# Receptance product at the end of the fourth tile, key product in the second, v' evicted ahead of the FFN passes, increments between first factors

## The chip, the cores and the metric

The kernel runs on 1 core of a Trainium2 chip. The metric is the device time of one execution in microseconds (us). Engines: TensorE (PE), VectorE (DVE), ScalarE (ACT), GpSimd (POOL), and SyncE (SP), which issues the DMAs.

## The reference

One layer over x of shape (16, 512, 128), 8 heads of width 128, chunks of 64 tokens:

```
xn = layernorm(x)
# linear attention with a softmax inside each chunk
q, k, v = xn @ Wq.T, xn @ Wk.T, xn @ Wv.T        # 8 heads of 128
g = sigmoid(xn @ Wg.T + bg)
q = rms_norm(q) * qk_gain;  k = rms_norm(k)
attn = softmax(mask(q k^T / sqrt(128)))          # within a chunk
y_in = attn @ v
kv = k^T v;  gamma = exp(sum(log g))             # per chunk
y_cross = q @ state;  state = state * gamma + kv # over the chunks
s = (y_in + y_cross) @ Wo.T
# feed-forward with token shift
xr = mu_r * xn + (1 - mu_r) * shift(xn);  xk likewise with mu_k
f = sigmoid(xr @ Wr.T) * (relu(xk @ Wk.T)^2 @ Wv.T)
out = x + s * silu(f)
```

## The kernel before

Work is cut into 64 tiles g of 128 tokens (two chunks): sequence s = g / 4, tile j = g % 4 of it. Weights are folded first: Wq and Wk of a head into one matrix (`a_hi`, `a_lo`), Wo and Wv into one (the v' columns of `w_hi`, `w_lo`). Products that need precision are three matmuls of split operands (hi x hi, hi x lo, lo x hi). Every engine runs its own program, written out by hand in one loop over g, and they meet at counting semaphores. In a slot g the following is worked on:

- A(g+2, 0..3): q and k of the tile after the next, of which only the squares are kept (`squares` on ScalarE, four passes a product, summed in `ssq`). `rms_stage` makes 1/rms of them (Ln, then Exp), R(g+2) transposes it, `rT_stage` evicts it, and SyncE spreads it through HBM over all partitions (`factors`, `spread`).
- P(s+1, h), `first_factor`: q-side factor of the next sequence, one product a head, evicted by ScalarE to `p_raw`; four in j=2 (h=0..3), four in j=3 (h=4..7). VectorE multiplies it with `spread` to `p_q`.
- scores(g) from `p_q`; on VectorE scaling into `own`, mask addition, maximum (`top`), subtraction of it (L990); exp on ScalarE (L789); sum, reciprocal and weights `att` on VectorE and GpSimd. turn(g-1) transposes `att` into the banks BK, `attT_stage` evicts it, attend(g-1) multiplies it with v'.
- B(g+1, 0..1): v' of the next tile, evicted by `v_stage` of ScalarE to `vp`.
- increment(g, half): state increment from `xn_hi`, `xn_lo` and the scaled v' (`v_scaled` on GpSimd, `v_hi` on ScalarE, `v_lo` on GpSimd); cross(g): the state's part of the output, from `p_dec`, made on GpSimd. VectorE adds increments to `state`.
- The feed-forward of the sequence and the preparation of the next share one PSUM bank, MI, in turn: r product (j=0), k product (end of j=0), transposed xn (j=1), v product (j=1), gate logits z (j=2), their sums (j=3). The sigmoids are made from abs, exp and Ln on ScalarE (`r_abs`, `r_exp`, `r_ln`; `f_abs`, `f_exp`, `f_ln`), a subtraction on VectorE (`r_log_stage`, `f_log_stage`) and exp.

A, B, P and R products take turns in two PSUM banks, PJ0 and PJ1, in the order of the table `order`, which `slot_jobs` writes; a product waits until the product two places before it has been evicted:

```
n = job[key]
need(pe, proj_read, n - 1)
return PJ[n % 2]
```

TensorE's program of a slot is: A 0, A 1, scores, turn, one MI product (r, transposed xn, z or gates), A 2, A 3, attend, cross, (v product in j=1), B 0, B 1, then in j=2 P 0, P 1, both increments, P 2, P 3, in j=3 P 4 to P 7, in j=0 both increments and the k product, in j=1 both increments, and R last.

Of the kernel before, what the change touches and what calls it, by code (L numbers as in the profile page):

```python
# [9 lines left out]
ACT = mybir.ActivationFunctionType  # L10
AX = mybir.AxisListType

P = 128
# [7 lines left out]
def build(nc, x, Wq, Wk, Wv, Wg, bg, Wo, gain, Wr, Wkf, Wvf, mu_r, mu_k, out):  # L21
    NSEQ, T, D = x.shape
    H = Wg.shape[0]
    DK = Wq.shape[0] // H
    NT = T // P
# [9 lines left out]
    def slot_jobs(g):  # L35
        s, j = divmod(g, NT)
        a = [("A", g + 2, k) for k in range(4)] if g + 2 < NG else []
        r = [("R", g + 2)] if g + 2 < NG else []
        b = [("B", g + 1, i) for i in range(2)] if g + 1 < NG else []
        p = [("P", s + 1, h) for h in range(H)] if s + 1 < NSEQ else []  # L40
        return a + b + {2: p[:HB], 3: p[HB:]}.get(j, []) + r

    order = [("A", g, k) for g in range(2) for k in range(4)]
    order += [("R", 0), ("R", 1)] + [("P", 0, h) for h in range(H)] + [("B", 0, 0), ("B", 0, 1)]
# [4 lines left out]
    with ExitStack() as ctx:  # L49
# [188 lines left out]
        def need(eng, s, n):  # L238
            if n > 0:
                eng.wait_ge(s, n)  # L240
# [72 lines left out]
        def _(pe):  # L313
# [22 lines left out]
            def A(g, k):  # L336
                if g < NG:
                    if k == 0 and g % NT == 0:
                        pe.wait_ge(xlo_ready, g // NT + 1)
                    project(("A", g, k), g, k)  # L340

            def B(g, i):
                if g < NG:
                    project(("B", g, i), g, 4 + i)
# [67 lines left out]
                    last.then_inc(gates_filled, 1)  # L412

            def r_stage(s):
                pe.wait_ge(xrk_ready, s + 1)
                pe.wait_ge(decay_ready, s + 1)
                for j in range(NT):
                    last = pe.matmul(MI[:, j * P:(j + 1) * P], xr[:, j * P:(j + 1) * P], small_wT[:, 0:D],
                                     start=True, stop=True)
                last.then_inc(r_filled, 1)  # L420

            def k_stage(s):
                pe.wait_ge(rlog_ready, s + 1)
                pe.matmul(MI[:, :], small_wT[:, D:2 * D], xk[:, :], start=True, stop=True).then_inc(k_filled, 1)
# [10 lines left out]
            def scores(g, half):  # L435
                s, j = divmod(g, NT)
                pe.wait_ge(pq_ready, 2 * g + half + 1)
                need(pe, lin_ready, g)
                for h in range(half * HB, (half + 1) * HB):
                    last = pe.matmul(SC[:, h * P:(h + 1) * P], p_q[g % 2][:, h, :],  # L440
                                     xT[s % 2][:, 1 + j * P:1 + (j + 1) * P], start=True, stop=True)
                last.then_inc(scores_filled, 1)
# [96 lines left out]
            pe.wait_ge(setup_read, 11)  # L539
            B(0, 0)  # L540
            B(0, 1)

            for g in range(NG):
                s, j = divmod(g, NT)
                A(g + 2, 0)
                A(g + 2, 1)
                scores(g, 0)
                scores(g, 1)
                turn(g - 1)
                if j == 0:  # L550
                    r_stage(s)
                if j == 1:
                    xT_stage(s + 1)
                if j == 2:
                    z_stage(s + 1)
                if j == 3:
                    gate_stage(s + 1)
                A(g + 2, 2)
                A(g + 2, 3)
                attend(g - 1)  # L560
                cross(g)
                if j == 1:
                    v_stage(s)
                B(g + 1, 0)
                B(g + 1, 1)
                if j == 2:
                    first_factor(s + 1, 0)
                    first_factor(s + 1, 1)
                if j == 3:
                    for h in range(HB, H):  # L570
                        first_factor(s + 1, h)
                increment(g, 0)
                increment(g, 1)
                if j == 0:
                    k_stage(s)
                if j == 2:
                    first_factor(s + 1, 2)
                    first_factor(s + 1, 3)
                R(g + 2)
            turn(NG - 1)  # L580
            attend(NG - 1)
# [3 lines left out]
        def _(act):  # L585
# [57 lines left out]
                                   MI[:, NT * H:3 * NT * H], ACT.Exp).then_inc(decay_ready, 1)  # L643

            def r_abs_stage(s):
                act.wait_ge(r_filled, s + 1)
                need(act, flog_ready, s)
                act.activation(l1p[:, :], MI[:, :], ACT.Abs).then_inc(rabs_done, 1)

            def r_exp_stage(s):  # L650
                act.wait_ge(rabs_done, s + 1)
# [117 lines left out]
            rstd_stage(1)  # L769
            v_stage(0, 0)  # L770
            v_stage(0, 1)

            for g in range(NG):
                s, j = divmod(g, NT)
                squares(g + 2, 0)
                if j == 1:
                    r_sig_stage(s)
                if j == 3:
                    f_sig_stage(s)
                squares(g + 2, 1)  # L780
                attT_stage(g - 1)
                if j == 1:
                    xT_stage(s + 1)
                v_hi_stage(g)
                squares(g + 2, 2)
                if j == 3:
                    decay_stage(s + 1)
                act.wait_ge(shifted_ready, g + 1)
                act.activation(own[g % 2][:, :, :], own[g % 2][:, :, :], ACT.Exp, scale=SCALE).then_inc(exp_ready, 1)  # L789
                squares(g + 2, 3)  # L790
                rms_stage(g + 2)
                if j == 0:
                    r_abs_stage(s)
                    r_exp_stage(s)
                if j == 1:
                    k_square_stage(s)
                if j == 2:
                    f_abs_stage(s)
                    f_exp_stage(s)
                if j == 0:  # L800
                    r_ln_stage(s)
                    if s == 0:
                        norm_stage(1)
                if j == 2:
                    f_ln_stage(s)
                    gate_log_stage(s + 1)
                    rstd_stage(s + 2)
                if j == 3:
                    norm_stage(s + 2)
                    xn_hi_stage(s + 1)  # L810
                v_stage(g + 1, 0)
                v_stage(g + 1, 1)
                if j == 2:
                    for h in range(HB):
                        first_factor(s + 1, h)
                if j == 3:
                    for h in range(HB, H):
                        first_factor(s + 1, h)
                if j == 0:
                    k_relu_stage(s)  # L820
                rT_stage(g + 2)
            attT_stage(NG - 1)

        @block.vector
        def _(dve):
# [149 lines left out]
            for g in range(NG):  # L975
# [15 lines left out]
                    .then_inc(shifted_ready, 1)  # L991
                dve.tensor_tensor(att[b][CH:P, :, 0:CH], SCh[CH:P, :, 0:CH], kr[CH:P, :, 0:CH], ALU.mult)\
                    .then_inc(lin_ready, 1)
                if g == 0:
                    shift_stage(1)
                if j == 1:
# [14 lines left out]
                if j == 0 and s > 0:  # L1011
                    y_stage(s - 1)
                pq_stage(g + 1)
                if j == 0:
                    r_log_stage(s)
                if j == 1:
                    ffn_stage(s)
                if j == 2:
# [127 lines left out]
```

## Time and profile before

| | |
|---|---|
| runs | 1044.31, 1045.78, 1046.75 us; median 1045.78 |
| profiled execution | 1046.2 us, of which the span from first to last instruction 1044.3 |
| mean granted TensorE clock | 0.996 |
| busy share of the span | TensorE 90%, ScalarE 75%, VectorE 68%, GpSimd 58% |
| DMA | 83.69 MB, queue q1 21.8% of 16 engines |

Busy shares are means over a loop whose four slots differ in work; what a slot is worth is read in its own timeline. The start of a matmul row is when it issued; its end is modelled, and matmuls overlap.

### The profile page before, as it was taken

The numbers are of one execution on the slowest core, as the hardware profiler recorded it, in microseconds if no ns is written. First come the engines' busy times: TensorE is split into PE (matmuls) and PEld (weight loads), VectorE is DVE, ScalarE is ACT, GpSimd is POOL, SyncE is SP. The second block draws the span as 40 slices with busy tenths as digits, with TensorE's granted clock in tenths as the row PEclk, the third lists the DMA queues.
The fourth block names the chain that finished last, engine by engine and source line by source line (L and its number), as shares of the span: only waits on it lengthen the run. The fifth ranks groups of instructions, "written<-read, shape, count | busy, mean of one in ns | idle before, by whom it ended". The sixth has DMA issues, their size and how long they took to land.

```text
span 1044.3 us, 18030 instructions
## 1 busy us (share of the span) xinstructions
PE 935.2 (90%) x5852; PEld 785.8 (75%) x5852; DVE 709.8 (68%) x1175; ACT 781.0 (75%) x3161; POOL 608.4 (58%) x505
## 2 busy tenths in 40 slices
PE   6898898998988989898998989989989988989986
PEld 5687777877867877787877877777777877878875
DVE  3576775857758576776758758577676757758575
ACT  5787777777777877867777777777868777777762
POOL 0375565747558375574746558475574756657374
PEclk9999999999999999999999999999999999999999
DMA  4221322221131221312213121221312212212220
GB/s 109 92 103 42 112 82 72 82 85 70 81 112 42 92 102 42 113 67 76 93 42 112 82 95 59 92 98 46 112 47 95 94 42 102 82 62 82 82 92 21
DMA packets 40989, 83.69 MB, mean 80 GB/s; under 512 B 3512, under 2 KB 32576, under 8 KB 32704
## 3 DMA queue, kind: packets, MB, share of 16 engines
q1 hardware_dynamic: 40896, 82.53, 21.8%
q8 instruction: 48, 0.79, 0.3%
q14 instruction: 45, 0.37, 0.1%
HBM read 77.80 MB, written 4.72 MB: 79 GB/s over the span
## 4 chain that ended last, share of the span: by engine, by line
PE 46%; ACT 28%; DVE 20%; issue 4%; POOL 1%; SPq 1%; DMA 0%; DVEq 0%; POOLq 0%
PE PJ L325 23%; PE SC L440 11%; ACT wqk_in L701 8%; DVE own L990 4%; ACT own L789 3%; DVE own L984 2%; DVE own L981 2%; DVE top L988 2%; DVE own L980 2%; PE BK L454 2%; ACT xn L606 2%; DVE p_q L930 2%; PE MI L431 2%; ACT p_raw L692 2%; ACT attT L732 2%
## 5 line engine op out<-in xcount | busy, mean ns | idle before, releaser
L701 ACT ACTIVATE wqk_in<-PJ 128x128 f32<-128x128 f32 x1008 | 265.5, 290 | 47.3 <-PE PJ L325 46.4
L1081 POOL TENSOR_TENSOR v_lo<-wv_in,v_hi 128x512 fp32r<-128x512 f32 x96 | 149.2, 1577 | 175.9 <-ACT v_hi L628 175.9
L1108 POOL TENSOR_TENSOR att<-own,inv_total 64x512 f32<-64x512 f32 x64 | 131.3, 2052 | 187.6 <-DVE inv_total L1007 186.4
L701 ACT ACTIVATION_READ_ACCUMULATOR wqk_in<-PJ 128x1 f32 x1008 | 222.2, 221 | 0.0
L325 PE MATMUL PJ<-w_hi,xT_hi 128*128 128x512 f32 x384 | 172.5, 449 | 19.5 <-ACT p_raw L692 12.6
L930 DVE TENSOR_TENSOR p_q<-p_raw,spread 128x512 f32<-128x512 f32 x128 | 109.4, 884 | 77.3 <-ACT p_raw L692 77.3
L980 DVE TENSOR_TENSOR own<-SC,spread 64x512 f32<-64x512 f32 x64 | 43.7, 682 | 171.1 <-PE SC L440 171.1
L325 PE MATMUL PJ<-w_hi,xT_lo 128*128 128x512 f32 x384 | 152.3, 397 | 0.0
L325 PE MATMUL PJ<-w_lo,xT_hi 128*128 128x512 f32 x384 | 152.1, 396 | 0.0
L468 PEld LDWEIGHTS OUT<-vp,attT 128*128 128x128 f32 x1024 | 125.5, 194 | 6.6 <-issue 1.1
L440 PEld LDWEIGHTS SC<-xT,p_q 128*128 128x128 f32 x1024 | 124.1, 192 | 5.8
L468 PE MATMUL OUT<-vp,attT 128*128 128x128 f32 x1024 | 126.4, 277 | 0.7 <-ACT attT L732 0.7
L440 PE MATMUL SC<-xT,p_q 128*128 128x128 f32 x1024 | 124.6, 275 | 0.0
L692 ACT ACTIVATE p_raw<-PJ 128x512 f32<-128x512 f32 x128 | 76.6, 599 | 52.4 <-PE PJ L325 45.9
L325 PEld LDWEIGHTS PJ<-w_hi,xT_hi 128*128 128x128 f32 x384 | 73.0, 190 | 56.5 <-ACT p_raw L692 18.3
L1068 POOL TENSOR_TENSOR wv_in<-vp,v_scale 128x512 f32<-128x512 f32 x96 | 100.6, 1068 | 24.1 <-ACT vp L724 21.7
L1097 POOL TENSOR_TENSOR wo_in<-p_q,q_decay 128x512 f32<-128x512 f32 x96 | 104.3, 1107 | 0.0
L732 ACT ACTIVATE attT<-BK 128x512 f32<-128x512 f32 x128 | 69.6, 595 | 42.8 <-PE BK L454 42.8
L724 ACT ACTIVATE vp<-PJ 128x512 f32<-128x512 f32 x128 | 70.4, 586 | 33.6 <-PE PJ L325 32.0
L480 PE MATMUL OUT<-woT,wo_in 128*128 128x128 f32 x768 | 93.6, 275 | 0.0
L480 PEld LDWEIGHTS OUT<-woT,wo_in 128*128 128x128 f32 x768 | 89.6, 192 | 0.0
L325 PEld LDWEIGHTS PJ<-w_hi,xT_lo 128*128 128x128 f32 x384 | 72.5, 189 | 17.1
(135 smaller groups left out, 1845.0 us busy)
## 6 DMA issues: line engine op xcount, KB each, us to landing
spread<-factors SPq DMA_DIRECT2D x64, 1024.0 KB, 4.6
xs<-in_x SPq DMA_DIRECT2D x16, 256.0 KB, 5.4
y<-in_x SPq DMA_DIRECT2D x16, 256.0 KB, 2.7
out<-y SPq DMA_DIRECT2D x16, 256.0 KB, 2.3
factors<-rT SPq DMA_DIRECT2D x64, 8.0 KB, 1.3
wqk_in<-in_Wq SPq DMA_DIRECT2D x1, 512.0 KB, 4.4
wqk_in<-in_Wk SPq DMA_DIRECT2D x1, 512.0 KB, 5.6
wo_in<-in_Wo SPq DMA_DIRECT2D x1, 512.0 KB, 4.8
```

The lines of the kernel that those rows point to most:

```text
L325: last = pe.matmul(pb[:, :], lhsT, rhs, start=(i == 0), stop=(i == len(hi_lo_pairs) - 1))
L440: last = pe.matmul(SC[:, h * P:(h + 1) * P], p_q[g % 2][:, h, :], xT[s % 2][:, 1 + j * P:1 + (j + 1) * P], start=True, stop=True)
L468: last = pe.matmul(OUT[:, j * P:(j + 1) * P], attT[g % 2][:, h, :], vp[g % 2][:, h * D:(h + 1) * D], start=(j == 0 and h == 0), stop=(h == ...
L480: last = pe.matmul(OUT[:, j * P:(j + 1) * P], p_dec[:, h, :], state[:, h, :], start=(h == 0), stop=False)
L692: act.activation(p_raw[s % 2][:, h, :], PJ[n % 2][:, :], ACT.Copy).then_inc(proj_read, 1)
L701: last = act.activation(junk[:, i, :], PJ[n % 2][:, i * D:(i + 1) * D], ACT.Square, accum_out=ssq[g % 2][:, k * HB + i:k * HB + i + 1])
L732: act.activation(attT[g % 2][:, half * HB:(half + 1) * HB, :], BK[half][:, :].rearrange("p (h t) -> p h t", h=HB), ACT.Copy)\
L930: dve.tensor_tensor(p_q[g % 2][:, hs, :], p_raw[s % 2][:, hs, j * P:(j + 1) * P], spread[g % 2][:, hs, :], ALU.mult).then_inc(pq_ready, 1)
L1068: pool.tensor_tensor(v_scaled[:, cs].rearrange("p (h d) -> p h d", h=HB), vp[g % 2][:, cs].rearrange("p (h d) -> p h d", h=HB), v_scale[:, ...
L1081: pool.tensor_tensor(v_lo[:, cs], v_scaled[:, cs], v_hi[:, cs].bitcast(F32), ALU.subtract)\
L1097: pool.tensor_tensor(p_dec[:, hs, :].rearrange("p h (a t) -> p (h a) t", a=2), p_q[b][:, hs, :].rearrange("p h (a t) -> p (h a) t", a=2), ...
L1108: pool.tensor_tensor(att[b][CH:P, :, CH:P], own[b][CH:P, :, :], over(inv_total[b][:, :], CH)[CH:P, :, :], ALU.mult).then_inc(att_b_ready, 1)
```

## The change

The r product of sequence s+1 moves from j=0 to the end of j=3 of sequence s (the first one in front of the loop), with its abs on ScalarE; its exp and Ln go between the squares of j=0. VectorE's `r_log_stage` moves from behind p_q to behind the linear part `lin`. The k product moves from the end of j=0 into j=1, behind A 1, and its relu and square behind the squares of A 1. P 4 and P 5 move in front of cross, with their evictions in front of `rms_stage`. In j=2 the increments stand between the first factors. v' is evicted in front of the passes that stood before it in j=0, j=1 and j=2; xn_hi moves to the end of j=3.

```diff
-        return a + b + {2: p[:HB], 3: p[HB:]}.get(j, []) + r
+        if j == 2:
+            return a + b + p[:HB] + r
+        if j == 3:
+            return a + p[HB:HB + 2] + b + p[HB + 2:] + r
+        return a + b + r
...
# TensorE, slot g
                 A(g + 2, 0)
                 A(g + 2, 1)
+                if j == 1:
+                    k_stage(s)
                 scores(g, 0)
                 scores(g, 1)
                 turn(g - 1)
-                if j == 0:
-                    r_stage(s)
...
                 attend(g - 1)
+                if j == 3:
+                    first_factor(s + 1, HB)
+                    first_factor(s + 1, HB + 1)
                 cross(g)
...
                 B(g + 1, 1)
                 if j == 2:
                     first_factor(s + 1, 0)
+                if j == 3:
+                    first_factor(s + 1, HB + 2)
+                    first_factor(s + 1, HB + 3)
+                    r_stage(s + 1)
+                increment(g, 0)
+                if j == 2:
                     first_factor(s + 1, 1)
-                if j == 3:
-                    for h in range(HB, H):
-                        first_factor(s + 1, h)
-                increment(g, 0)
-                increment(g, 1)
-                if j == 0:
-                    k_stage(s)
-                if j == 2:
                     first_factor(s + 1, 2)
                     first_factor(s + 1, 3)
+                increment(g, 1)
                 R(g + 2)
# ScalarE, slot g
                 squares(g + 2, 0)
+                if j == 0:
+                    r_exp_stage(s)
...
                 squares(g + 2, 1)
+                if j == 0:
+                    r_ln_stage(s)
+                if j == 1:
+                    k_relu_stage(s)
+                    k_square_stage(s)
                 attT_stage(g - 1)
...
                 squares(g + 2, 3)
+                if j == 3:
+                    first_factor(s + 1, HB)
+                    first_factor(s + 1, HB + 1)
                 rms_stage(g + 2)
-                if j == 0:
-                    r_abs_stage(s)
-                    r_exp_stage(s)
-                if j == 1:
-                    k_square_stage(s)
+                if g == 0:
+                    norm_stage(1)
                 if j == 2:
                     f_abs_stage(s)
                     f_exp_stage(s)
-                if j == 0:
-                    r_ln_stage(s)
-                    if s == 0:
-                        norm_stage(1)
-                if j == 2:
-                    f_ln_stage(s)
-                    gate_log_stage(s + 1)
-                    rstd_stage(s + 2)
                 if j == 3:
                     norm_stage(s + 2)
-                    xn_hi_stage(s + 1)
                 v_stage(g + 1, 0)
                 v_stage(g + 1, 1)
                 if j == 2:
-                    for h in range(HB):
-                        first_factor(s + 1, h)
+                    first_factor(s + 1, 0)
+                    f_ln_stage(s)
+                    gate_log_stage(s + 1)
+                    first_factor(s + 1, 1)
+                    first_factor(s + 1, 2)
+                    first_factor(s + 1, 3)
+                    rstd_stage(s + 2)
                 if j == 3:
-                    for h in range(HB, H):
-                        first_factor(s + 1, h)
-                if j == 0:
-                    k_relu_stage(s)
+                    first_factor(s + 1, HB + 2)
+                    first_factor(s + 1, HB + 3)
+                    r_abs_stage(s + 1)
                 rT_stage(g + 2)
+                if j == 3:
+                    xn_hi_stage(s + 1)
# VectorE, slot g
                     .then_inc(lin_ready, 1)
+                if j == 0:
+                    r_log_stage(s)
...
                 pq_stage(g + 1)
-                if j == 0:
-                    r_log_stage(s)
```

The order of instructions, at three places. TensorE, end of slot j=0 of the first sequence and start of j=1, before (into PJ: A products; into MI: the k product; `rms` is R; SC are the scores):

```order
L496 MATMUL BK1<-v_hi,xn_lo 128x512
L424 MATMUL MI<-xk,small_wT 128x512
L359 MATMUL PJ0<-ident,rms2 16x128
L325 MATMUL PJ1<-w_hi,xT_hi0 128x512
L325 MATMUL PJ1<-w_lo,xT_hi0 128x512
L325 MATMUL PJ1<-w_hi,xT_lo0 128x512
L325 MATMUL PJ0<-w_hi,xT_hi0 128x512
L325 MATMUL PJ0<-w_lo,xT_hi0 128x512
L325 MATMUL PJ0<-w_hi,xT_lo0 128x512
L440 MATMUL SC<-xT0,p_q1 128x128 x8
```

The same place of the change:

```order
L501 MATMUL BK1<-v_hi,xn_lo 128x512
L363 MATMUL PJ0<-ident,rms2 16x128
L329 MATMUL PJ1<-w_hi,xT_hi0 128x512
L329 MATMUL PJ1<-w_lo,xT_hi0 128x512
L329 MATMUL PJ1<-w_hi,xT_lo0 128x512
L329 MATMUL PJ0<-w_hi,xT_hi0 128x512
L329 MATMUL PJ0<-w_lo,xT_hi0 128x512
L329 MATMUL PJ0<-w_hi,xT_lo0 128x512
L429 MATMUL MI<-xk,small_wT 128x512
L445 MATMUL SC<-xT0,p_q1 128x128 x8
```

The k product has moved from in front of R to behind the two A products of the next slot, ahead of the scores.

ScalarE, slot j=2 of the first sequence from the FFN's abs on, before (`l1p` is the FFN's pass, `z_l1p` the gates', `vp` is v', `p_raw` the first factors):

```order
L674 ACTIVATE l1p<-ffn 128x512
L678 ACTIVATE l1p<-l1p 128x512
L682 ACTIVATE l1p<-l1p 128x512
L633 ACTIVATE z_l1p<-z_neg 128x32
L635 ACTIVATE z_l1p<-z_l1p 128x32
L597 ACTIVATE ln_var<-mean_var,eps 128x4
L599 ACTIVATE rstd<-ln_var 128x4
L724 ACTIVATE vp<-PJ 128x512 x2
L692 ACTIVATE p_raw<-PJ 128x512 x4
L718 ACTIVATE rT<-PJ 16x128
```

The same place of the change:

```order
L683 ACTIVATE l1p<-ffn 128x512
L687 ACTIVATE l1p<-l1p 128x512
L733 ACTIVATE vp<-PJ 128x512 x2
L701 ACTIVATE p_raw<-PJ 128x512
L691 ACTIVATE l1p<-l1p 128x512
L641 ACTIVATE z_l1p<-z_neg 128x32
L643 ACTIVATE z_l1p<-z_l1p 128x32
L701 ACTIVATE p_raw<-PJ 128x512 x3
L605 ACTIVATE ln_var<-mean_var,eps 128x4
L607 ACTIVATE rstd<-ln_var 128x4
L727 ACTIVATE rT<-PJ 16x128
```

v' has moved in front of the FFN's Ln, the two gate passes and the two of `rstd`, and Ln and the gate passes lie between the first two first factors.

ScalarE, from the norm in slot j=3 of the first sequence to v_hi in slot j=0 of the second, before:

```order
L606 ACTIVATE xn<-xs,minus_mean,rstd 128x128 x4
L620 ACTIVATE xn_hi<-xn 128x512
L724 ACTIVATE vp<-PJ 128x512 x2
L692 ACTIVATE p_raw<-PJ 128x512 x4
L718 ACTIVATE rT<-PJ 16x128
L701 ACTIVATE wqk_in,ssq<-PJ 128x128 x8
L732 ACTIVATE attT<-BK 128x512 x2
L628 ACTIVATE v_hi<-wv_in 128x512 x2
```

The same place of the change (`l1p` is here the receptance: abs, exp, Ln):

```order
L614 ACTIVATE xn<-xs,minus_mean,rstd 128x128 x4
L733 ACTIVATE vp<-PJ 128x512 x2
L701 ACTIVATE p_raw<-PJ 128x512 x2
L657 ACTIVATE l1p<-MI 128x512
L727 ACTIVATE rT<-PJ 16x128
L628 ACTIVATE xn_hi<-xn 128x512
L710 ACTIVATE wqk_in,ssq<-PJ 128x128 x4
L661 ACTIVATE l1p<-l1p 128x512
L710 ACTIVATE wqk_in,ssq<-PJ 128x128 x4
L665 ACTIVATE l1p<-l1p 128x512
L741 ACTIVATE attT<-BK 128x512 x2
L636 ACTIVATE v_hi<-wv_in 128x512 x2
```

Two first factors have left the end of j=3; r's abs stands ahead of rT, xn_hi behind it, and r's exp and Ln lie between the squares and attT.

## Rows read from the trace of the kernel before

**Rows 1.** The page, busy time by engine.
```profile
PE 935.2 (90%) x5852; PEld 785.8 (75%) x5852; DVE 709.8 (68%) x1175; ACT 781.0 (75%) x3161; POOL 608.4 (58%) x505
```

**Rows 2.** First and last k product; one period: busy PE, PEld, DVE, ACT, POOL, PEclk, DMA.
```profile
53.74 1.02 PE L424 MATMUL MI<-xk,small_wT 128*128 128x512 f32 x2
997.74 1.13 PE L424 MATMUL MI<-xk,small_wT 128*128 128x512 f32 x2 [1.60 <-DVE log_sig L877]
557.60:620.59 62.99, 57.45 (x362) 48.30 (x362) 43.76 (x73) 48.36 (x197) 37.67 (x32) 1.00 0.21 81
```

**Rows 3.** Waits of TensorE: us in total, times, longest.
```profile
PE PJ L325 <- ACT vp L724: 28.8, 30, 1.4
PE MI L424 <- DVE log_sig L877: 24.0, 15, 1.6
PE MI L431 <- ACT k_act L670: 16.8, 16, 1.3
PE PJ L325 <- ACT p_raw L692: 12.9, 31, 0.4
```

**Rows 4.** Timeline of TensorE, 562 to 626: start, us, line, operands [idle before].
```profile
573.45 0.48 PE L325 MATMUL PJ<-w_hi,xT_hi 128*128 128x512 f32 x1
...
584.37 0.39 PE L325 MATMUL PJ<-w_lo,xT_hi 128*128 128x512 f32 x1
584.60 0.40 PE L325 MATMUL PJ<-w_hi,xT_lo 128*128 128x512 f32 x1
586.36 0.50 PE L325 MATMUL PJ<-xT_hi,a_hi 128*128 128x512 f32 x1 [1.36 <-ACT vp L724]
...
591.50 0.50 PE L325 MATMUL PJ<-w_hi,xT_hi 128*128 128x512 f32 x1 [0.41 <-ACT p_raw L692]
...
603.43 0.50 PE L325 MATMUL PJ<-xT_hi,a_hi 128*128 128x512 f32 x1 [0.56 <-ACT vp L724]
...
607.42 0.50 PE L325 MATMUL PJ<-w_hi,xT_hi 128*128 128x512 f32 x1 [0.42 <-ACT p_raw L692]
...
620.59 1.12 PE L424 MATMUL MI<-xk,small_wT 128*128 128x512 f32 x2 [1.60 <-DVE log_sig L877]
621.58 0.48 PE L325 MATMUL PJ<-w_hi,xT_hi 128*128 128x512 f32 x1
```

**Rows 5.** Timeline of ScalarE, slots j=2, j=3 and j=0.
```profile
583.07 0.62 ACT L674 ACTIVATE l1p<-ffn 128x512 f32<-128x512 f32 x1
...
585.72 1.07 ACT L724 ACTIVATE vp<-PJ 128x512 f32<-128x512 f32 x2
587.36 0.60 ACT L692 ACTIVATE p_raw<-PJ 128x512 f32<-128x512 f32 x1 [0.57 <-PE PJ L325]
...
600.74 1.64 ACT L606 ACTIVATE xn<-xs,minus_mean,rstd 128x128 f32<-128x128 f32 x4
...
612.32 1.15 ACT L628 ACTIVATE v_hi<-wv_in 128x512 fp32r<-128x512 f32 x2
```

**Rows 6.** Timeline of VectorE: the subtraction in j=1 and in j=2.
```profile
565.22 0.69 DVE L990 TENSOR_TENSOR own<-own,top 128x512 f32<-128x512 f32 x1
...
579.78 1.09 DVE L990 TENSOR_TENSOR own<-own,top 128x512 f32<-128x512 f32 x1
```

**Rows 7.** Timeline of GpSimd, slots j=2 and j=0 (574.34: scaled v).
```profile
574.34 1.04 POOL L1068 TENSOR_TENSOR wv_in<-vp,v_scale 128x512 f32<-128x512 f32 x1
...
579.03 1.30 POOL L1081 TENSOR_TENSOR v_lo<-wv_in,v_hi 128x512 fp32r<-128x512 f32 x1 [0.65 <-ACT v_hi L628]
...
584.23 3.29 POOL L1108 TENSOR_TENSOR att<-own,inv_total 64x512 f32<-64x512 f32 x1 [2.20 <-DVE inv_total L1007]
...
613.03 1.30 POOL L1081 TENSOR_TENSOR v_lo<-wv_in,v_hi 128x512 fp32r<-128x512 f32 x1 [6.24 <-ACT v_hi L628]
```

**Rows 8.** SyncE's issue of a spread in j=1, and the page's time to landing.
```profile
624.06 0.33 SPq L285 DMA_DIRECT2D spread<-factors  x1
...
spread<-factors SPq DMA_DIRECT2D x64, 1024.0 KB, 4.6
```

More of the change, by code:

```diff
@@ L414, in r_stage @@
             def r_stage(s):
[L415 to L420, printed above, removed]
+                if s < NSEQ:
+                    pe.wait_ge(xrk_ready, s + 1)
+                    pe.wait_ge(decay_ready, s + 1)
+                    for j in range(NT):
+                        last = pe.matmul(MI[:, j * P:(j + 1) * P], xr[:, j * P:(j + 1) * P], small_wT[:, 0:D],
+                                         start=True, stop=True)
+                    last.then_inc(r_filled, 1)
             def k_stage(s):
@@ L541, in _ @@
             B(0, 1)
+            r_stage(0)
             for g in range(NG):
@@ L645, in r_abs_stage @@
             def r_abs_stage(s):
-                act.wait_ge(r_filled, s + 1)
-                need(act, flog_ready, s)
-                act.activation(l1p[:, :], MI[:, :], ACT.Abs).then_inc(rabs_done, 1)
+                if s < NSEQ:
+                    act.wait_ge(r_filled, s + 1)
+                    need(act, flog_ready, s)
+                    act.activation(l1p[:, :], MI[:, :], ACT.Abs).then_inc(rabs_done, 1)
             def r_exp_stage(s):
@@ L771, in _ @@
             v_stage(0, 1)
+            r_abs_stage(0)
             for g in range(NG):
```

## Prediction

> **What bounds the kernel now.** I read the page's engine lines, one period of the main loop, TensorE's waits, then the timelines of that period. TensorE is busy 90% of the span, ScalarE 75% [rows 1]: neither is full, so look for who waits for whom. The loop is regular: the k product of the first sequence starts at 53.74 and that of the last at 997.74 [rows 2], 944.00 us for 15 sequences, 62.9 each; the period shown (557.60 to 620.59) is 62.99, with the granted clock at 1.00 throughout. TensorE runs at its higher level, 2.4 GHz, so nothing is to be had there. TensorE's own waits name four places: v' evictions (28.8 us, 30 times), the k product waiting for log_sig (24.0, 15 times), the FFN's v product waiting for k_act (16.8, 16 times), first-factor evictions (12.9, 31 times) [rows 3].
>
> Call the four tiles of a sequence j=0..3. Their slots start at 573.45 (j=2), 591.50 (j=3), 607.42 (j=0) and 621.58 (j=1, the k row before it being the last product of j=0) [rows 4]: 18.05, 15.92 and 14.16 us, which leaves 14.86 for j=1. Matmuls of 512 columns issue 0.23 apart (584.37, 584.60), while a row's modelled end lies 0.40 after its start; so a printed idle time is 0.17 short of the issue time lost. The first P product of j=2 could have issued at 584.83 and did at 586.36: 1.53 lost, 1.36 printed [rows 4]. In the same way I get, per slot: j=0 1.75 (k) + 0.27 (B 1); j=1 1.2 (v) + 0.2; j=2 1.53 + 0.66 (next A waits for the fourth P eviction) + 0.16; j=3 0.72 + 0.66 + 0.31. Together 7.4 us of 62.99; TensorE needs 55.6 to issue everything. Five of the printed idles are 1.36, 0.41, 0.56, 0.42 and 1.60 [rows 4], the sixth is the v product's, 16.8 / 16 = 1.05 [rows 3]: 5.4, with 0.17 each 6.4 lost; the other 1.0 are small pieces without a printed wait.
>
> **The change, step by step.** No instruction is added to or removed from a sequence; the sum is made of waits. Times below count from a slot's first A product.
>
> k product. It now stands in j=1 behind two A products. Its 0.96 of issue (620.59 to R and the next slot at 621.58) [rows 4] moves along; its wait goes. It needs log_sig, which VectorE now computes in j=0 in front of the softmax sum, at about 9.4 (lin ends at 8.7, one pass of 0.69 follows); the k product asks at 11.9 + 1.5. Gain 1.75. k_act is ready about 4.8 into j=1 (squares to 2.02, sigmoid's exp 0.52, squares to 3.56, relu 0.54, square 0.6), and the v product asks at 10.5: gain 1.2, and 0.2 because the rT eviction no longer stands behind k_relu.
>
> j=2. ScalarE began the FFN's abs at 583.07, ran exp and Ln and four small passes, and reached v' at 585.72 [rows 5], 12.27 into the slot. A product is ready to be evicted 1.00 after its first matmul (586.36, 587.36) [rows 4, 5], which for B 0 is 10.90. Nothing ahead of abs moves, so abs still starts at 9.62; now only it and exp (0.65 each) stand ahead of v': v' 10.93, half of its 1.07 for B 0, P 0 at 11.50 instead of 12.91. Then P 0, increment, P 1, P 2, P 3, increment: P 3 needs P 1 read, which follows Ln of the FFN (0.54) and the two gate passes (0.4): P 1 evicted 14.12 to 14.62, P 3 starts at 14.67 (wait 0.26); the second increment (0.70) covers P 3's eviction, 15.68 to 16.29, all but 0.16. Loss in j=2: 0.12 + 0.26 + 0.16, against 2.35.
>
> j=3. P 4 and P 5 now issue ahead of cross, from 8.03, and are evicted (0.60 each, 587.36) [rows 5] from 9.02 to 10.33, ahead of rms (0.46) and the norm (1.6, at 600.74) [rows 5]. xn_hi no longer stands behind the norm. v' can start at 12.34; B 0, now 1.5 later on TensorE, is ready at 12.22; P 6 starts at 12.89 (wait 0.2), P 7 after it, then the r product (0.81), which covers P 7's eviction: the next A follows without wait. Loss 0.25 against 1.69. The price: r's abs (0.53) now precedes the rT eviction and xn_hi (0.5) follows it, so squares of j=0 start at 1.28 instead of 1.01, and A 1 waits 0.04.
>
> j=0. Here a new stall appears. ScalarE has r's exp and Ln (0.54 each) in front of attT: squares 1.28 to 2.30, exp to 2.84, squares to 3.86, Ln to 4.40, attT to 5.40. v_hi starts then (before: 612.32, which is 4.90) [rows 5]. v_lo on GpSimd starts 0.71 after v_hi (613.03 after 612.32), at 6.1, and takes 1.30 [rows 7]. VectorE's subtraction of the maximum wants to start at 6.5. The row at 579.78 shows what happens: 1.09 instead of the 0.69 of 565.22, ending 0.54 after the v_lo of 579.03 [rows 6, 7]. So it ends at 7.95, exp runs to 8.51, squares to 9.53, B 1 starts at 9.58 where issue alone would have it at 8.35: 1.23 lost, against 0.27. The slot is 11.9 long, and v' evicted at once behind rms keeps the next A free.
>
> xn_hi at the end of the sequence starts GpSimd's chain later: xn_lo (the form of v_lo, 1.30), v_scale 0.2, then scaled v 1.04 a half [rows 7], ready at 4.95; v_hi asks for the second half at 5.9. Margin 1.0, cost nothing. The spread DMA: y is ready some 1.1 later in j=0 than before (the DVE's r log passes 0.65 ahead of it, the chain 0.4), so the spread issued 16.64 after j=0's start (624.06) goes at 17.7, and lands 4.6 later [rows 8], 10.4 into j=1; p_q asks for it at 11.7. Margin 1.3, cost nothing.
>
> VectorE and GpSimd take turns where both read SBUF: att on GpSimd is 3.29 in j=2 (584.23), across VectorE's p_q passes [rows 7]. With each pass so alternating, the last state update of j=1 ends 3.1 into j=2, where the transposes ask at 3.26: hidden with 0.1 to spare. The Trainium skill, SBUF — State Buffer, "Who interferes with whom", says that a DVE instruction with two SBUF inputs and a GpSimd instruction that reads SBUF exclude each other, and whoever issues first keeps the other out for its whole length. By it the sum stays 971 where GpSimd issues ahead of the subtraction alone, and becomes 993 where it also issues ahead of the mask additions, rival A. The rows of the subtraction and of att agree; no row shows a held mask addition in a full slot.
>
> Sum. Losses fall from 7.4 to 0.54 + 0.25 + 1.27 + 0 = 2.1, plus some 0.1 of restart for each of four waits: 2.5. The period becomes 55.6 + 2.5 = 58.1, 4.9 less. Fifteen periods: 73.5. In the last sequence j=0 gives 2.25 and the rest nothing, as TensorE waits for VectorE there. The first j=0 gives 0.5 less than the others (the norm of sequence 1 stands in it). The early r and its abs lie in a prologue where TensorE waits for VectorE: nothing. 73.5 + 2.2 - 0.5 = 75.2 from the profiled execution's 1046.2: 971. Its time is 0.4 over the median of the runs, so 971 stands for both.
>
> **The rivals.**
> A. VectorE and GpSimd collide more. In j=0 scaled v ends at 4.95 and the mask addition starts at 5.05; in j=2 p_dec and scaled v now run up to 6.6 across the mask addition at 4.9. A mask addition held by one GpSimd pass ends up to 0.9 later, and exp with it: twice 0.9 a period less 0.3 already in the sum, 1.5 x 15 = 22: 993. For: margins of 0.1. Against: in the period shown the mask additions were never held.
> B. The subtraction is not held in j=0 (GpSimd issues after it) and j=2's Ln fits: 0.4 + 0.4 less a period: 959. The floor, with no wait at all, is 1046.2 - 15 x 7.4 - 2 = 933; nothing in the rows leads there.
> C. Only the k and v waits go; what ScalarE gives early in j=2 and j=3 it takes back, as it is one queue with 48.4 us of work a period: 2.95 x 15 = 44: 1002. Against: in both slots v' waited behind passes that nobody on TensorE asked for.
> D. Slower. GpSimd's chain from xn_hi to scaled v, now begun 0.8 into j=0, holds v_hi, and with it everything on ScalarE. If xn_lo and both halves of scaled v were held as att was at 584.23 (3.29 instead of 1.04 to 1.30, 2.1 each) [rows 7], v_hi would be 6.3 late; 1.0 is margin, so 5.3 lost against 4.9 gained: 0.4 x 15 = 6 slower, 1052. It decides from 5.9 of delay. Against: VectorE has only two passes of two SBUF inputs in that stretch.
> E. The new order moves the waits without reducing them: no change.
>
> **How the numbers follow.** Forecast (958 to 986) 0.66, A (986 to 1000) 0.13, B (under 958) 0.07, C (1000 to 1040) 0.09, E 0.02, D 0.03. The likeliest gives 971; with A's lower part the range 956 to 992 holds 8 in 10. A measurement here tells 0.2%, about 2 us, from no change. Faster: 0.66 + 0.13 + 0.07 + 0.09 = 0.95; same 0.02; slower 0.03.
>
> **What would show it.** k's product without idle in front; the v product too; the period at 58; idle before P 0 in j=2 under 0.3; in j=0 a wait of about 1.0 before the second v' product, released by the squares, with the subtraction at 1.1 or more; the A behind j=3 without wait. Wrong would make me: mask additions at over 0.7, v_hi waiting for scaled v, the spread landing after p_q asks, or state updates on which the transposes wait.

## The result and the profile after

The changed kernel takes 966.99 us, median of 4 runs (965.98 to 967.72), against 1046.16 for the kernel before in the same comparison: ratio 0.9245, 95% interval 0.9229 to 0.9261. The forecast was 971. Its profiled execution has a span of 965.2.

The page after, busy time by engine and the chain that ended last:

```profile
PE 920.4 (95%) x5852; PEld 786.9 (82%) x5852; DVE 727.7 (75%) x1175; ACT 776.0 (80%) x3161; POOL 617.7 (64%) x505
PE 79%; DVE 11%; ACT 6%; issue 1%; POOL 1%; SPq 1%; DMA 0%; POOLq 0%; DVEq 0%
```

TensorE is now busy 95% of a shorter span, and four fifths of the chain that sets the end is its own work. The same instructions run as in [rows 1]. TensorE's waits in total, to be held against [rows 3]:

```profile
PE PJ L329 <- ACT wqk_in L710: 22.2, 18, 2.8
...
PE PJ L329 <- ACT vp L733: 0.9, 3, 0.6
PE PJ L329 <- ACT p_raw L701: 0.3, 1, 0.3
```

The wait for the squares in the kernel before:

```profile
PE PJ L325 <- ACT wqk_in L701: 3.5, 3, 1.8
```

Of the four waits of before, those for log_sig (24.0) and k_act (16.8) are not printed any more, and those for v' (28.8) and first factors (12.9) are down to 0.9 and 0.3. The wait for the squares has grown from 3.5 to 22.2 us. One period of the changed kernel, and TensorE's timeline at the places of [rows 4] (start, us, operands, idle before):

```profile
516.98:574.63 57.65, 56.37 (x365) 48.34 (x363) 43.75 (x73) 47.91 (x197) 38.64 (x31) 1.00 0.25 88
```

```profile
516.98 0.47 PE L329 MATMUL PJ<-w_hi,xT_hi 128*128 128x512 f32 x1
...
518.46 1.02 PE L429 MATMUL MI<-xk,small_wT 128*128 128x512 f32 x2
519.31 1.95 PE L445 MATMUL SC<-xT,p_q 128*128 128x128 f32 x16
...
527.37 1.06 PE L436 MATMUL MI<-small_wT,k_act 128*128 128x128 f32 x8
...
531.09 0.48 PE L329 MATMUL PJ<-w_hi,xT_hi 128*128 128x512 f32 x1
...
542.78 0.50 PE L329 MATMUL PJ<-xT_hi,a_hi 128*128 128x512 f32 x1 [0.16 <-ACT vp L733]
...
547.45 0.50 PE L329 MATMUL PJ<-w_hi,xT_hi 128*128 128x512 f32 x1
...
562.79 0.48 PE L329 MATMUL PJ<-w_hi,xT_hi 128*128 128x512 f32 x1
...
572.40 0.50 PE L329 MATMUL PJ<-w_hi,xT_hi 128*128 128x512 f32 x1 [1.11 <-ACT wqk_in L710]
...
574.63 0.48 PE L329 MATMUL PJ<-w_hi,xT_hi 128*128 128x512 f32 x1
```

The slots start at 516.98 (j=1), 531.09 (j=2), 547.45 (j=3), 562.79 (j=0) and 574.63. What to see here: the k product (518.46) and the FFN's v product (527.37) have no idle in front, P 0 of j=2 waits 0.16 where it waited 1.36 [rows 4], the first A products of the slots print none, and one long wait is left, 1.11 in front of B 1 in j=0. The granted clock is 1.00 in this period as in [rows 2], so none of the difference is clock.

| slot | before | walked | measured after |
|---|---|---|---|
| j=0 | 14.16 | 11.9 | 11.84 |
| j=1 | 14.86 | 14.4 | 14.11 |
| j=2 | 18.05 | 16.3 | 16.36 |
| j=3 | 15.92 | 15.3 | 15.34 |
| period | 62.99 | 58.1 | 57.65 |

(The walked slots follow from the prediction's losses, with the r and k products' issue moved: for j=2, 18.05 - 2.35 + 0.54. They add up to 57.9; the forecast of 58.1 has 0.2 more, of the four restarts.) The period shown is a usual one but for j=2: of the 15 slots j=2, 11 take 16.2, three 16.4 and one 17.3. From the first slot j=1 to the sixteenth it is 943.8 us before (15 periods of 62.92 in the mean) and 865.2 after (57.68). That is 78.6 of the 79.1 us by which the span got shorter; the other 0.5 lies behind the last period, and in front of the first nothing was gained.

VectorE and GpSimd in the changed kernel's j=0: the mask addition, the maximum, the subtraction, and v_lo beside them, to be held against [rows 6, 7]:

```profile
567.97 0.69 DVE L998 TENSOR_TENSOR own<-own,mask 128x512 f32<-128x512 f32 x1
568.70 0.69 DVE L1002 TENSOR_REDUCE top<-own 128x8 f32<-128x512 f32 x1
569.42 1.24 DVE L1004 TENSOR_TENSOR own<-own,top 128x512 f32<-128x512 f32 x1
```

```profile
568.83 1.28 POOL L1095 TENSOR_TENSOR v_lo<-wv_in,v_hi 128x512 fp32r<-128x512 f32 x1 [0.90 <-ACT v_hi L636]
```

v_lo begins at 568.83, 0.59 before the subtraction asks, and the subtraction takes 1.24 instead of 0.69. In j=2 the mask addition is held too, by p_dec, as rival A had it:

```profile
535.97 1.35 DVE L998 TENSOR_TENSOR own<-own,mask 128x512 f32<-128x512 f32 x1
```

but there the subtraction behind it is free (0.69), and exp starts 7.71 into the slot instead of 7.46. This mask addition is held in all 15 sequences: 0.90 to 0.93 us in 11 of them, 1.34 or 1.35 in three, 1.49 in one, against 0.69 alone. In the 11, exp starts 7.26 to 7.29 into the slot, ahead of the 7.46 of before, as the subtraction behind it was held there (1.09) and no longer is, and P 0 prints no wait. The one is in the longest slot (17.3). There the spread for `p_q` had been issued at 349.64 and landed 7.4 later instead of the median 4.7, after VectorE had asked for it:

```profile
357.06 2.53 DVE L944 TENSOR_TENSOR p_q<-p_raw,spread 128x512 f32<-128x512 f32 x2 [2.49 <-DMA spread<-factors]
...
362.83 1.49 DVE L998 TENSOR_TENSOR own<-own,mask 128x512 f32<-128x512 f32 x1
```

It cost that sequence 1.1 us, the only one of its kind in the execution.

### The profile page after: what moved, and what is told of

Read it like the earlier page. It is cut to its first block, busy times and chain, and to the rows that moved or that the text cites. A ratio compares the mean times of both kernels' runs of the same rounds, so it can differ in the third digit from the quotient of the medians.

```text
span 965.2 us, 18030 instructions
## 1 busy us (share of the span) xinstructions
PE 920.4 (95%) x5852; PEld 786.9 (82%) x5852; DVE 727.7 (75%) x1175; ACT 776.0 (80%) x3161; POOL 617.7 (64%) x505
## 4 chain that ended last, share of the span: by engine, by line
PE 79%; DVE 11%; ACT 6%; issue 1%; POOL 1%; SPq 1%; DMA 0%; POOLq 0%; DVEq 0%
PE PJ L329 34%; PE SC L445 11%; PE OUT L473 8%; PE OUT L485 8%; PE BK L459 4%; ACT wqk_in L710 3%; DVE own L1004 3%; PE BK L499 2%; PE BK L500 2%; PE BK L501 2%; DVE own L998 2%; DVE own L995 2%; DVE top L1002 2%; DVE own L994 2%; PE MI L436 1%; PE MI L423 1%
## 5 line engine op out<-in xcount | busy, mean ns | idle before, releaser
L1122 POOL TENSOR_TENSOR att<-own,inv_total 64x512 f32<-64x512 f32 x64 | 122.3, 1910 | 163.4 <-DVE inv_total L1023 142.7
L710 ACT ACTIVATION_READ_ACCUMULATOR wqk_in<-PJ 128x1 f32 x1008 | 216.4, 216 | 0.0
L329 PE MATMUL PJ<-w_hi,xT_hi 128*128 128x512 f32 x384 | 172.8, 450 | 22.8 <-ACT wqk_in L710 22.2
L944 DVE TENSOR_TENSOR p_q<-p_raw,spread 128x512 f32<-128x512 f32 x128 | 121.7, 980 | 70.8 <-ACT p_raw L701 68.3
L1082 POOL TENSOR_TENSOR wv_in<-vp,v_scale 128x512 f32<-128x512 f32 x96 | 112.8, 1196 | 6.0 <-ACT vp L733 2.3
L733 ACT ACTIVATE vp<-PJ 128x512 f32<-128x512 f32 x128 | 75.4, 596 | 25.8 <-PE PJ L329 21.3
L1057 POOL TENSOR_TENSOR xn_lo<-xn,xn_hi 128x512 fp32r<-128x512 f32 x16 | 20.9, 1305 | 105.3 <-ACT xn_hi L628 79.7
```

The costliest lines, as they stand in the source:

```text
L329: last = pe.matmul(pb[:, :], lhsT, rhs, start=(i == 0), stop=(i == len(hi_lo_pairs) - 1))
L710: last = act.activation(junk[:, i, :], PJ[n % 2][:, i * D:(i + 1) * D], ACT.Square, accum_out=ssq[g % 2][:, k * HB + i:k * HB + i + 1])
L733: act.activation(vp[g % 2][:, i * BANK:(i + 1) * BANK], PJ[n % 2][:, :], ACT.Copy)\
L944: dve.tensor_tensor(p_q[g % 2][:, hs, :], p_raw[s % 2][:, hs, j * P:(j + 1) * P], spread[g % 2][:, hs, :], ALU.mult).then_inc(pq_ready, 1)
L1082: pool.tensor_tensor(v_scaled[:, cs].rearrange("p (h d) -> p h d", h=HB), vp[g % 2][:, cs].rearrange("p (h d) -> p h d", h=HB), v_scale[:, ...
L1122: pool.tensor_tensor(att[b][CH:P, :, CH:P], own[b][CH:P, :, :], over(inv_total[b][:, :], CH)[CH:P, :, :], ALU.mult).then_inc(att_b_ready, 1)
```

## Experiments

The theory: the time is the sum of TensorE's issue and of its waits for evictions, and each wait can be walked from the order of ScalarE's queue, as the prediction did. The rivals: ScalarE is one queue, so what is given early is taken back later (C of the prediction); or VectorE and GpSimd are the bound (A). All comparisons are with the kernel before on the same chip; "the change" is at 966.99. Periods are means of 15 in the profiled execution, from the first slot j=1 to the sixteenth; a slot's length is the median of its 15. In the change the slots are 14.11 (j=1), 16.23 (j=2), 15.36 (j=3) and 11.85 (j=0).

**e1, the k product alone moved.**

```diff
# kernel before, TensorE
                 A(g + 2, 1)
+                if j == 1:
+                    k_stage(s)
...
-                if j == 0:
-                    k_stage(s)
# ScalarE: k_relu_stage, k_square_stage behind squares(g + 2, 1) in j == 1
```

> The kernel before with one part of the change: the k product behind A 1 of j=1, its relu and square behind the squares of A 1. My theory, waits on TensorE counted from the trace of before: the k wait (1.75) goes, but v' still stands behind r's three passes in j=0, so the next slot's first A product waits for the second v' eviction (ends 619.95 there): j=0 becomes 12.6 instead of 14.16; in j=1 k adds 0.85 of issue and the waits for k_act (1.2) and rT (0.2) go. Saved 2.1 a period, 15 periods: about 1014. Rival (the waits simply vanish, nothing behind them): 1.75 + 1.2 + 0.2 a period, 998. Rival (the moved work costs elsewhere what it gives): 1035 or more.

1008.59 us (1007.96 to 1009.13), ratio 0.9641 (0.9627 to 0.9656); period 60.43. TensorE's timeline at the end of j=0 and start of j=1 in e1:

```profile
537.85 0.28 PE L359 MATMUL PJ<-ident,rms 128*16 128x128 f32 x1 [0.52 <-ACT vp L724]
538.34 0.50 PE L325 MATMUL PJ<-w_hi,xT_hi 128*128 128x512 f32 x1 [0.21 <-ACT vp L724]
539.83 1.02 PE L424 MATMUL MI<-xk,small_wT 128*128 128x512 f32 x2
```

The slot j=0 starts at 525.77 and the next at 538.34: 12.57, as walked (12.6). The k wait is gone and R and the first A product wait for v' instead, which still stands behind r's passes. The measured 38 us lie between theory (32) and the rival of waits that simply vanish (48). Half of the 0.4 a period that I missed is in j=1 (14.12), where the same error turns up as in the prediction (below); the other half is in j=2 (17.86 instead of 18.04), where the subtraction is no longer held by v_lo (0.69 instead of 1.09) and exp starts at 7.28. Note that k waits for nothing here, although r is still late.

**e2, v' of j=2 behind the FFN's Ln and the gates again.**

```diff
                     f_exp_stage(s)
+                    f_ln_stage(s)
+                    gate_log_stage(s + 1)
...
                     first_factor(s + 1, 0)
-                    f_ln_stage(s)
-                    gate_log_stage(s + 1)
                     first_factor(s + 1, 1)
```

> The changed kernel with one part undone: in j=2 v' is evicted behind the FFN's Ln and the two gate passes again (rstd stays where the change put it). Theory: v' 0.93 later, so P 0 waits 0.9 longer; without Ln and the gate passes between the first factors P 3 no longer waits (0.16). 0.75 a period: 978. Rival (ScalarE is one queue, it only shifts): 967 to 969.

980.14 us (978.81 to 982.64), ratio 0.9376 (0.9359 to 0.9393): 13 slower than the change, period 58.46. P 0 of j=2 in e2:

```profile
550.41 0.51 PE L329 MATMUL PJ<-xT_hi,a_hi 128*128 128x512 f32 x1 [0.78 <-ACT vp L733]
```

Among slots with the short mask addition P 0 prints 0.74 to 0.78 here and nothing in the change, and j=2 is 17.00 instead of 16.23. The rival that ScalarE only shifts its work is out.

**e3, P 4 and P 5 of j=3 behind v' again.**

```diff
-            return a + p[HB:HB + 2] + b + p[HB + 2:] + r
+            return a + b + p[HB:] + r
...
# TensorE and ScalarE: first_factor(s + 1, HB), (s + 1, HB + 1) back in front of (s + 1, HB + 2)
```

> The changed kernel with P 4 and P 5 behind v' of j=3 again, on TensorE and on ScalarE; r stays at the end of j=3, xn_hi too. Theory from the timelines: what removed the waits of j=3 was the move of xn_hi (0.5 out of v's way) and the r product covering the eviction of P 7, not the place of P 4 and P 5: v' starts at 10.8, P 4 waits 0.15, P 6 0.15. Same length within 0.1: 967 to 969. Rival (the place of P 4 and P 5 is what removed the 0.72 there): 0.5 a period or more, 975 or above.

968.41 us (966.93 to 969.39), ratio 0.9256 (0.9242 to 0.9270); not to be told from the change by the times. In the traces j=3 is 15.48 instead of 15.36, the other slots are the same: this part of the change is worth 0.1 a period, 2 us at most.

**e4, both increments of j=2 together.**

```diff
                 if j == 2:
                     first_factor(s + 1, 0)
+                    first_factor(s + 1, 1)
...
                 increment(g, 0)
+                increment(g, 1)
                 if j == 2:
-                    first_factor(s + 1, 1)
                     first_factor(s + 1, 2)
                     first_factor(s + 1, 3)
-                increment(g, 1)
```

> The changed kernel with both increments of j=2 together again, behind P 1 (P 0, P 1, increment, increment, P 2, P 3). Theory: the second increment no longer covers the eviction of P 3; the next A waits 0.6 instead of 0.13: 0.5 a period, 974. Rival (nothing waits there, as P 3's own wait of 0.16 goes): 966.

971.72 us (970.90 to 972.47), ratio 0.9289 (0.9275 to 0.9303), period 58.05, j=2 16.67 instead of 16.23: 4.7 slower. The A behind the last first factor waits for its eviction again:

```profile
550.45 0.50 PE L329 MATMUL PJ<-w_hi,xT_hi 128*128 128x512 f32 x1 [0.41 <-ACT p_raw L701]
```

**e12, xn_hi directly behind the norm again.**

```diff
                     norm_stage(s + 2)
+                    xn_hi_stage(s + 1)
...
                 rT_stage(g + 2)
-                if j == 3:
-                    xn_hi_stage(s + 1)
```

> The changed kernel with xn_hi directly behind the norm of j=3 again, in front of v'. Theory: v' starts 0.5 later in j=3 and P 6 waits 0.5 longer, but the squares of the next j=0 start 0.3 earlier, v_hi and the squares of A 3 with them, and B 1's wait shrinks by up to 0.3. Net 0.2 to 0.5 a period: 970 to 974. Rival (xn_hi's place is free, as that of P 4 and P 5 was): 967. Rival (it carries the whole gain of j=3, 1.4 a period): 985 or more.

971.26 us (970.68 to 971.70), ratio 0.9288 (0.9275 to 0.9301), period 57.91: 4.3 slower. P 6 of j=3 and B 1 of j=0 in e12:

```profile
562.93 0.51 PE L329 MATMUL PJ<-xT_hi,a_hi 128*128 128x512 f32 x1 [0.49 <-ACT vp L733]
...
574.82 0.50 PE L329 MATMUL PJ<-w_hi,xT_hi 128*128 128x512 f32 x1 [0.99 <-ACT wqk_in L710]
```

P 6 waits 0.49 for v'; B 1 waits 0.99 instead of 1.11, since the squares of j=0 are earlier. j=3 is 0.49 longer and j=0 0.16 shorter: half a microsecond moved in front of v' comes back in small part.

**e5, r back in j=0, behind v'.**

```diff
# TensorE: r_stage(s) behind turn(g - 1) in j == 0, not at the end of j == 3
# ScalarE, j == 0: r_abs, r_exp, r_ln behind v_stage, in front of rT_stage
# VectorE, j == 0: r_log_stage behind pq_stage
```

> The changed kernel with the r product back in j=0 behind turn, its abs, exp and Ln behind v' of j=0 (in front of rT), and its logarithm on VectorE behind p_q again. Theory: j=3 loses 0.89 of issue but the next A then waits 0.6 for P 7's eviction; j=0 gains 0.81 of issue and loses 1.0 of the B 1 wait; r's three passes (1.9) stand in front of rT, so A 1 of j=1 waits 0.8. Net 0.3 a period slower than the change: 972. Rival (the move of r is where the gain is): 980 or more. Rival (r in j=0 costs nothing once v' is first): 963 to 968.

986.89 us (985.96 to 990.17), ratio 0.9445 (0.9426 to 0.9464); period 58.97, 1.3 longer than the change where I had said 0.3. The rival, that this move carries much of the gain, had it (980 or more). TensorE and VectorE at the start of j=1 in e5:

```profile
526.93 0.50 PE L329 MATMUL PJ<-w_hi,xT_hi 128*128 128x512 f32 x1 [0.46 <-ACT rT L727]
528.92 1.12 PE L429 MATMUL MI<-xk,small_wT 128*128 128x512 f32 x2 [1.02 <-DVE log_sig L889]
```

```profile
525.33 2.93 DVE L942 TENSOR_TENSOR p_q<-p_raw,spread 128x512 f32<-128x512 f32 x2
528.19 0.68 DVE L889 SCALAR_TENSOR_TENSOR log_sig<-MI,l1p 128x512 f32<-128x512 f32 x1
```

The expectation had a wait of A 1 and none of the k product. Both are there: A 1 waits 0.46 for rT, and behind it k waits another 1.02 for log_sig, which is late because p_q in front of it on VectorE takes 2.93 for its two passes. ScalarE's Ln starts at 526.10, so log_sig (528.19) stood behind p_q, and not behind Ln. e5 puts back both r's passes and the place of its logarithm on VectorE; how the 20 us divide between them was not tested. The slot j=1 is 2.0 longer than in the change, j=0 0.4 shorter.

**e11, k back at the end of j=0, r left in j=3.**

```diff
-                if j == 1:
-                    k_stage(s)
...
                 increment(g, 1)
+                if j == 0:
+                    k_stage(s)
# ScalarE: k_relu_stage in front of rT_stage in j == 0, k_square_stage behind rms_stage in j == 1
```

> The changed kernel with the k product, its relu and its square back at their old places (end of j=0, in front of rT, behind rms of j=1); r stays in j=3. Theory: the k product has log_sig in time now and does not wait; but relu in front of rT makes A 1 of j=1 wait 0.2 and v waits for k_act again, about 1.1: 1.3 a period, 986. Rival (once r is early the place of k is of no matter): 967 to 970. Rival (k waits for log_sig as before): 995 or more.

990.92 us (990.21 to 992.01), ratio 0.9475 (0.9460 to 0.9489), period 59.14. The k product and the v product of j=1 in e11:

```profile
527.99 1.02 PE L429 MATMUL MI<-xk,small_wT 128*128 128x512 f32 x2
539.90 1.16 PE L436 MATMUL MI<-small_wT,k_act 128*128 128x128 f32 x8 [1.03 <-ACT k_act L679]
```

k has its log_sig in time wherever it stands, once r is early; what its place in j=1 gives is that its square comes early on ScalarE. The time, 990.9, lies between the theory (986) and the rival of k still waiting (995): A 1 and v wait as said, and each wait brings some 0.1 of restart that I had left out. The two moves overlap rather than add up: k's move alone gives 38 us (e1), but only 24 on top of the rest of the change (e11), and undoing r's move costs 20 (e5). The move of r alone, on the kernel before, was not run.

**e6 and e7, the new wait in j=0: exp behind the squares of A 3.**

```diff
+                if j in (0,):                # e7: (0, 2)
+                    squares(g + 2, 3)
                 act.wait_ge(shifted_ready, g + 1)
                 act.activation(own[g % 2][:, :, :], own[g % 2][:, :, :], ACT.Exp, scale=SCALE).then_inc(exp_ready, 1)
-                squares(g + 2, 3)
+                if j not in (0,):
+                    squares(g + 2, 3)
```

> The changed kernel, where in j=0 ScalarE takes the squares of A 3 in front of exp of own, which waits for VectorE's subtraction held by v_lo. Theory: B 1's wait (1.28) is what is left in j=0; the squares are then done at about 571.2 on the clock of the changed kernel's trace instead of 572.3, and the wait goes; exp ends 0.6 later and VectorE has the logarithm of r to do meanwhile. VectorE and GpSimd have only 0.3 to spare in j=1 and j=2, so part comes back: 0.6 a period, 958. Rival, all of it stays: 950. Rival, VectorE and GpSimd are already the bound: 965 to 967.

> As the last, and the same in j=2, where ScalarE idles 0.66 in front of exp. Theory: v' 0.5 earlier there, the wait of P 0 (0.32) and part of those of P 3 and the next A go: another 0.3 a period, 953. Rival, VectorE's chain in j=2 (mask addition held by p_dec) or GpSimd sets that slot: no gain over the last.

e6: 956.43 us (955.72 to 958.68), ratio 0.9152 (0.9137 to 0.9167), period 57.04. e7: 955.38 us (954.74 to 955.63), ratio 0.9136 (0.9121 to 0.9151), period 56.91. The wait for the squares is down to 2.4 us in all of e6. j=0 is 1.08 shorter (10.77), j=1 0.41 longer (14.52) and j=2 up to 0.2 longer: 0.64 a period gained, as forecast. What came back in j=1 is at VectorE, as forecast too: the scores are split in two, the second half asked for at 513.0 and issued at 513.33, when the second p_q pass is done (it happens in 14 of the 15 sequences). Later in j=1 p_q waits for the spread DMA, which nobody had forecast, but only three times in the execution:

```profile
512.13 1.05 PE L445 MATMUL SC<-xT,p_q 128*128 128x128 f32 x8
513.33 1.16 PE L445 MATMUL SC<-xT,p_q 128*128 128x128 f32 x8
```

```profile
521.82 2.66 DVE L947 TENSOR_TENSOR p_q<-p_raw,spread 128x512 f32<-128x512 f32 x2 [0.24 <-DMA spread<-factors]
```

e7's second swap adds 1.05 us by the medians, within the intervals; the 0.3 a period that I expected of it are not there.

**e8, r's Ln behind the squares of A 2.**

```diff
-                if j == 0:
-                    r_ln_stage(s)
...
                 squares(g + 2, 2)
+                if j == 0:
+                    r_ln_stage(s)
```

> The changed kernel with r's Ln in j=0 behind the squares of A 2 instead of in front of attT. Theory: v_hi and v_lo start 0.5 earlier, v_lo lets the subtraction go 0.5 earlier, Ln fills the idle time in front of exp: B 1's wait shrinks by 0.5, 0.5 a period, 960. If GpSimd's v_lo is not what holds the subtraction, it is as long as before (1.24) and the gain is nil: 967.

963.02 us (961.39 to 965.59), ratio 0.9213 (0.9193 to 0.9234), period 57.38: 0.3 a period instead of 0.5, and only 0.16 of it in j=0 (11.69), where the edit is; the rest is that the long slots of j=2 (16.4, 17.3) do not occur in this execution. v_lo is 564.59 there with the scores at 560.48, 4.11 behind, against 568.83 and 564.56, 4.27 behind, in the change: attT has to wait for TensorE's turn, so most of Ln's place is lost. The subtraction is still held, 1.09.

**e9, v_hi behind the squares of A 2, and e10, e9 with e6.**

```diff
-                v_hi_stage(g)
+                if j != 0:
+                    v_hi_stage(g)
                 squares(g + 2, 2)
+                if j == 0:
+                    v_hi_stage(g)
```

> The changed kernel with v_hi of j=0 behind the squares of A 2 on ScalarE instead of in front of them. Theory: v_lo on GpSimd then starts after VectorE's subtraction instead of 0.6 before it, so the subtraction takes 0.69 instead of 1.24; exp and the squares of A 3 end 0.6 earlier, and B 1's wait shrinks from 1.28 to about 0.7; v_lo is still done when the increments ask. 0.6 a period: 958. Rival (the 1.24 has another cause than v_lo): the subtraction stays above 1.0 and the time at 966 to 968.

> Both v_hi behind the squares of A 2 and the squares of A 3 in front of exp, in j=0. Theory: the wait of B 1 is gone with the second alone, so the first adds only that VectorE is 0.5 earlier in j=0, which relieves the scores of j=1 (0.2); but v_lo is later and the second increment may wait 0.3. Between 953 and 957, no difference from the swap of exp alone. Rival, the two add up: 950 or less.

e9: 956.79 us (956.46 to 957.56), ratio 0.9150 (0.9135 to 0.9165), period 57.07, with j=0 at 11.33 instead of 11.85. VectorE, GpSimd and TensorE in j=0 of e9:

```profile
563.08 0.69 DVE L1007 TENSOR_TENSOR own<-own,top 128x512 f32<-128x512 f32 x1
```

```profile
563.52 2.68 POOL L1098 TENSOR_TENSOR v_lo<-wv_in,v_hi 128x512 fp32r<-128x512 f32 x2 [1.92 <-ACT v_hi L636]
```

```profile
565.56 0.50 PE L329 MATMUL PJ<-w_hi,xT_hi 128*128 128x512 f32 x1 [0.64 <-ACT wqk_in L710]
```

The subtraction starts 6.63 into the slot as in the change; what differs for it is the time of v_lo, and it takes 0.69 again: v_lo was what held it. B 1 waits 0.64 instead of 1.11. e10: 952.30 us (951.55 to 957.34), ratio 0.9115 (0.9091 to 0.9139), just under the forecast. By the median it is the fastest version here, 14.7 us under the change, but its interval overlaps those of e6, e7 and e9. The execution with its profile is the slowest of its four (957.34), so its period is not given.

Not tried singly: v' ahead of the two passes of `rstd` in j=2, and the place of r's logarithm on VectorE.

## Why the prediction was right

- The k product: no wait before it, as forecast. An early r removes it with k at its old place (e11), and k's new place removes it with r late (e1), where v' still stood behind r's passes and the slot was longer. With v' first and r late the wait is back (e5).
- The v product: no wait, and e11 shows that the early square is the cause.
- j=2: P 0 was to lose 0.12. In the slot shown it lost 0.32 (0.16 printed), since exp started 0.25 later behind a held mask addition; P 3 was to lose 0.26 and lost 0.16. That slot came out 0.06 off. In 11 of 15 sequences v' starts 10.88 into the slot (forecast 10.93), P 0 prints no wait, and the slot is 16.2. e2 and e4 show what the two edits of this slot carry: 13 and 4.7 us.
- j=3: the length was right. The prediction listed P 4 and P 5 first, with the xn_hi move and the cover of P 7's eviction; e3 shows that their place is worth 2 us at most and e12 that xn_hi's is worth 4.3 us. That the r product covers P 7's eviction fits e5, where without it the first A of j=0 again prints a wait (6.7 us over 16 for first factors): the slot is 15.29 without r's 0.81 of issue and 15.36 with it.
- j=0: the new stall was forecast at 1.23 of issue time and is 1.28, by the mechanism given (e9 for the subtraction held by v_lo, e6 for exp in front of the squares).
- The mechanism of rival A happened in one of its two places, the mask addition of j=2, which the prediction named among the signs of its being wrong. Its price did not come: the mask addition was 0.2 longer in most sequences and 0.66 in three, and the subtraction behind it, held for 1.09 before, took 0.69. So exp started 0.2 earlier in most, and 0.25 later, not 0.9, in three. The forecast had not counted on these two cancelling; that part of the hit is luck. Rivals B to E did not happen. For D: scaled v was early enough, as v_hi starts 5.34 into j=0 with no idle before it, where 5.40 was forecast.
- The spread was to land 1.3 before p_q asked for it. p_q of j=1 asks at 11.2 and not 11.7, so the usual margin is 0.8, and once in 15 sequences the DMA took longer than that.
- The term that was mis-sized is j=1, and with it the 55.6 of issue that was carried over: 14.11 instead of 14.4. I priced k at 0.96 and v at 0.91, as they stood behind a wait; without one they issue in 0.85 (518.46 to 519.31) and 0.81 (527.37 to 528.18). A 1 issues in 0.70 (517.76 to 518.46), where behind its wait for rT it took 0.81 (559.56 to 560.37 before). A removed wait also removes the restart, about 0.1 each; the 55.6 still had those of before in it, and the sum added four more. With the 0.3 of j=1 taken off, the period is right within 0.1.
- The 4 us between 971 and 967 are the difference of two errors. The 15 periods gave 78.6 us where 73.5 were forecast. The ends gave 0.5 where the forecast had 1.7: it credited a gain to the first j=0, but the first slot j=1 starts at 54.94 before and at 54.89 after.

## What to carry to other kernels

Where one engine is fed by a second through two buffers, walk the second engine's queue slot by slot and ask of each eviction what stands in front of it that nobody waits for. Here such walks gave the time within 0.6% for the change and for 11 of 12 variants; the one that missed by 15 us (e5) had left out a wait behind a third engine's queue. Undo parts singly before crediting them: one move here was worth almost nothing, and one gave 38 us alone but 24 on top of the rest, because two moves removed the same wait. After the walk, ask which pass the new order puts in front of the next wait: here it was exp waiting for a held VectorE pass in front of squares that free a bank, and swapping the two gave another 1%.

## What the runs showed of the hardware

- A subtraction of VectorE with both operands in SBUF took 1.09 to 1.26 when a GpSimd pass that reads SBUF had begun 0.6 to 0.75 before it, and 0.69 when that pass was moved behind it (e9). The Trainium skill, SBUF — State Buffer, "Who interferes with whom", says so for two SBUF inputs, and that the first to issue keeps the other out; the trace agrees. Two p_q passes in a row beside GpSimd took 2.93 at the end of j=0 in e5. In j=1 of the change (528.18) they took 1.28, and GpSimd's `att` (527.79) took 2.58 instead of 1.4: there it was GpSimd that was kept out.
- A matmul group behind a wait of TensorE took 0.1 longer to issue than the same group without one: k 0.96 and 0.85, v 0.91 and 0.81, A 1 0.81 and 0.70.
- The same spread DMA of 1 MB landed 4.7 us after its issue in the median of the change, and once 7.4.
